# A decoder layer whose per-batch loop on one core is reordered: two of four output products are put into the next batch's first eight heads

## The chip, the core and the metric

The kernel runs on one core of one Trainium2 chip. The core has four computing engines with queues of their own: TensorE (PE in the profile, its weight loads PEld), VectorE (DVE), ScalarE (ACT) and GpSimd (POOL). SyncE (SP) issues most of the DMAs. Within a queue the order of the program is kept; between queues only semaphores order anything. The metric is the device time in microseconds: the median was 1512.42 us over three runs, from 1512.11 to 1512.97.

## The reference, cut to what matters

```python
# B, T, C = 8, 512, 256; H = 16 heads of D = 16; 8 experts, 2 of them per token
x = x + attn(layernorm(x))        # q, k by rope and an RMS norm; causal softmax; projection
x = x + xattn(layernorm(x), ctx)  # h = ctx[b] x^T (1024 x 512); a = gelu(h) * h; out = a^T ctx[b]
x = x + ffn(layernorm(x))         # sigmoid router, top 2 of 8 experts, and a shared expert
```

The change is in the first two lines and in the norm that leads to the third.

## The kernel before

Phase 1 runs the eight batches one after another (B = 8). Phase 2 is the shared expert and the routing, phase 3 the experts; neither is changed. In phase 1 every engine has a `begin(b, before)` and a `finish(b, more)`, called in a loop over seven batches: `finish(it)`, then `begin(it + 1, it)`. With b the batch at hand, n = b + 1 and a tile being 128 of the 512 tokens (NT = 4), a batch goes through five stretches, which the prediction calls A to E.

- **A**, heads 0 to 7 (`begin`). Per head h TensorE makes the transposed scores (`scoresT`, L1497, banks 0 to 2), ScalarE exponentiates them in two parts (`exponentials`, L1044), GpSimd masks the diagonal tiles (`causal`, L1287). In between TensorE makes the plain scores of head h + 8 (`scores`, L1473, banks 3 to 5), from which VectorE takes row maxima (`maxima`, L640), four instructions a head and a copy to half precision after each fourth head. These are transposed (`maxT`, L1484 on TensorE, L1036 on ScalarE) and put into the queries by a DMA of SyncE (L412); `scoresT` of a group of four heads waits for that DMA. The previous batch's tail also stands here: the third norm (`total3`, `spread3`, `norm3`, `xh_high` on ScalarE, L1057 to L1071; `minus_mean3`, `root3`, `xh_low` on GpSimd, L1247 to L1277), its transposes (`tr3`, L1567; `norm3_T`, L1075) and the router's product (`gate`, L1576). At the end comes `values(b, 0)` (L1511), the product of probabilities and values of four heads.
- **B**, heads 8 to 15 (first half of `finish`): the same without `scores`, then `values` 1 to 3, the first of which VectorE takes out (`take`, L655) and divides (`divide`, L663 to L668). Between them the next batch's query and key products (`qk`, L1435) of tiles 0 to 2 and value products (`v`, L1446) of tiles 0 and 1. Rope itself is four steps: `qk_out` on ScalarE (L997, L998), `rope_in` on VectorE (L571, L576), `rope_sin` and `rope_add` on GpSimd (L1266, L1273; only `root1`, L1235, the first norm's root, stands at head 13 of GpSimd's queue, and rope behind head 15), then `rope_root` (ScalarE, L1015, a square root), `rope_inverse` and `rope_norm` (VectorE, L584 to L590).
- **C**: `qk` of tile 3, projection (L1521), residual and second norm (L674, L544, L546, L549; `root2`, L1240 and L1242), their transposes (`tr2`, L1530).
- **D**: eight hidden products (`hidden`, L1547) with a GELU each (L1127) and a multiplication (`activate`, L685). Between them the next batch's queries and keys are built: `aug_high` (ScalarE, L1025), `aug_low` (VectorE, L599), `augT` (TensorE, L1461), `query_T` (VectorE, L610), `key_T` (ScalarE, L1031).
- **E**: the output product `xout` (L1557), per tile two parts of four row blocks; every row block is two records of the trace. After each part stands `scores` of one of the next batch's heads 0 to 7, and `residual2` (L689) adds the output to `res`. VectorE takes the maxima of heads 0 to 6 here; head 7 follows in A (EARLY = 7).

ScalarE keeps one table of functions loaded: exponential, square root and GELU have three different ones, and each change is an ACT_TABLE_LOAD in its queue.

All buffers are fixed. Before the change the activated hidden values (`act`) lie in the same memory as the probabilities, so that `begin` starts with

```python
pe.wait_ge(x2_ready, at(before, NT, NT))   # L1604: all four output tiles are added
```

## Time and profile before

| What | Value |
|---|---|
| median of the runs | 1512.42 us |
| the profiled execution | 1513.8 us, of which 1512.1 us are its span |
| mean granted TensorE clock in it | 0.949 of full |
| PE, DVE, ACT, POOL busy in the span | 1322.3, 938.8, 703.3, 699.6 us |
| phase 1 ends (first product of phase 2) | at 830.74 us |

A row of the timeline is one instruction, or several alike in succession ("x4"), with start, duration, engine, line, output and input; in brackets stands how long the engine had been idle and what released it. TensorE's durations overlap, as a product is in flight when the next is issued: what a product takes of the engine is the distance of starts.
### The profile page before, as it was taken

How to read it: one execution, taken by the hardware profiler on the slowest of the kernel's cores; microseconds unless marked ns; L12 is line 12 of the kernel's file. 1: busy time of each engine (PE TensorE's matmuls, PEld its weight loads, DVE VectorE, ACT ScalarE, POOL GpSimd, SP SyncE). 2: the span in 40 equal slices, each digit the busy share in tenths (PEclk: the TensorE clock that was granted, in tenths of full speed). 3: DMA queues.
4: the chain of work that ended last, by engine and by line, in shares of the span. 5: the costliest groups of instructions: out<-in, count | busy, mean ns of one | idle time of the engine just before them, and what ended most of it. 6: DMA issues, size and time to landing. Idle time of an engine off the chain costs nothing.

```text
span 1512.1 us, 32720 instructions
## 1 busy us (share of the span) xinstructions
PE 1322.3 (87%) x9538; PEld 885.5 (59%) x9539; DVE 938.8 (62%) x2466; ACT 703.3 (47%) x1373; POOL 699.6 (46%) x1263
## 2 busy tenths in 40 slices
PE   5689889998899988998876898896999999999993
PEld 3245445454454544545434565555888888888883
DVE  4869778597785976858731563534555565565561
ACT  2454666556655466564643565543232232332330
POOL 4262453624636246252433256753454554554551
PEclk8699999999999999999988999998999999999997
DMA  4000210201202012020221455552222222332234
GB/s 149 29 8 23 83 58 14 98 28 64 76 14 98 28 43 97 14 98 0 102 80 42 159 162 145 131 148 79 42 45 45 49 45 45 49 47 43 49 49 125
DMA packets 61774, 102.19 MB, mean 68 GB/s; under 512 B 7712, under 2 KB 51182, under 8 KB 59198
## 3 DMA queue, kind: packets, MB, share of 16 engines
q1 hardware_dynamic: 44685, 80.99, 16.5%
q0 software_dynamic: 17024, 20.53, 8.8%
q14 instruction: 48, 0.39, 0.1%
q8 instruction: 17, 0.28, 0.1%
HBM read 74.30 MB, written 31.60 MB: 70 GB/s over the span
## 4 chain that ended last, share of the span: by engine, by line
PE 62%; POOL 10%; ACT 8%; issue 7%; DVE 6%; DMA 4%; DVEq 0%; SPq 0%; ACTq 0%; POOLq 0%
PE ps L1787 14%; PE ps L1773 14%; PE ps L1547 8%; PE ps L1557 4%; PE ps L1511 4%; PE ps L1473 3%; PE ps L1497 3%; POOL slot_dram L1354 3%; PE ps L1435 3%; DMA work_region<-in_wu 3%; POOL weights_region L1266 2%; ACT weights_region L1044 2%; PE ps L1706 2%; PE ps L1461 2%; PE ps L1691 2%
## 5 line engine op out<-in xcount | busy, mean ns | idle before, releaser
L1212 ACT ACTIVATE work_region<-ps,bup 128x256 f32<-128x256 f32 x312 | 130.8, 470 | 320.1 <-PE ps L1773 315.9
L640 DVE CUSTOM_DVE_ANT_0 ps<-ps,work_region 128x512 f32<-128x512 f32 (+3 forms) x512 | 234.9, 521 | 32.6 <-PE ps L1473 30.0
L1787 PE MATMUL ps<-weights_region,work_region 128*128 x1872 | 219.0, 273 | 5.1 <-DVE work_region L958 0.5
L1287 POOL TENSOR_SCALAR_AFFINE_SELECT weights_region<-weights_region 128x128 f32<-128x128 f32 x512 | 140.3, 300 | 159.4 <-ACT weights_region L1044 155.2
L1773 PE MATMUL ps<-work_region,weights_region 128*128 128x256 f16 x1872 | 212.5, 274 | 1.1 <-DVE work_region L950 1.1
L1044 ACT ACTIVATE weights_region<-ps 128x512 f32<-128x512 f32 (+1 forms) x256 | 166.1, 701 | 81.0 <-PE ps L1497 78.1
L1787 PEld LDWEIGHTS ps<-weights_region,work_region 128*128 128x128 f16 x1872 | 177.0, 98 | 38.2 <-issue 16.7
L1773 PEld LDWEIGHTS ps<-work_region,weights_region 128*128 x1872 | 184.0, 98 | 23.4 <-issue 1.4
L1400 POOL DMA_INDIRECT res_dram<-work_region,g_dest x78 | 134.8, 1728 | 80.7 <-DVE work_region L972 62.9
L1473 PE MATMUL ps<-weights_region 128*128 128x512 f16 (+3 forms) x512 | 112.7, 315 | 22.2 <-DVE work_region L640 19.5
L1547 PE MATMUL ps<-work_region,weights_region 128*128 128x512 f32 x256 | 125.2, 637 | 4.2 <-ACT work_region L1052 4.2
L1497 PE MATMUL ps<-weights_region 128*128 128x384 f16 (+3 forms) x512 | 103.0, 307 | 24.2 <-ACT weights_region L1044 21.6
L1557 PE MATMUL ps<-weights_region 128*128 128x256 f32 x512 | 120.9, 381 | 0.0
L1691 PE MATMUL ps<-work_region,w_shared 128*128 128x512 f16 x384 | 98.5, 395 | 18.6 <-DMA work_region<-xt_dram 9.6
L878 DVE TENSOR_TENSOR work_region<-work_region 128x512 f16<-128x512 f32 x64 | 54.8, 857 | 94.5 <-ACT work_region L1188 93.9
L958 DVE TENSOR_TENSOR work_region<-work_region 128x512 f16<-128x512 f32 x156 | 108.0, 692 | 5.4
L966 DVE TENSOR_TENSOR work_region<-ps,work_region 128x512 f32<-128x512 f32 x39 | 27.0, 691 | 129.9 <-PE ps L1787 129.9
L1706 PE MATMUL ps<-w_shared,work_region 128*128 128x256 f16 x768 | 100.1, 279 | 2.7 <-DVE work_region L878 2.7
L1473 PEld LDWEIGHTS ps<-weights_region 128*128 128x128 f16 x512 | 45.9, 99 | 95.7 <-DVE work_region L640 64.8
L1557 PEld LDWEIGHTS ps<-weights_region 128*128 128x128 f32 x512 | 92.9, 190 | 10.6 <-issue 0.5
L1390 POOL DMA_INDIRECT work_region<-xh_dram,g_token x78 | 77.2, 990 | 46.2 <-POOL g_token L1386 33.8
L956 DVE CAST work_region<-work_region 128x512 f16<-128x512 f32 x156 | 66.6, 427 | 49.8 <-ACT work_region L1212 49.8
(165 smaller groups left out, 2072.2 us busy)
## 6 DMA issues: line engine op xcount, KB each, us to landing
work_region<-in_x SPq DMA_DIRECT2D x16, 512.0 KB, 3.6
weights_region<-in_ctx SPq DMA_DIRECT2D x8, 1024.0 KB, 6.4
weights_region<-in_ctxT SPq DMA_DIRECT2D x8, 1024.0 KB, 8.4
work_region<-in_wu SPq DMA_DIRECT2D x8, 1024.0 KB, 7.3
work_region<-in_wd SPq DMA_DIRECT2D x8, 1024.0 KB, 9.0
work_region<-in_xT SPq DMA_DIRECT2D x8, 512.0 KB, 5.0
x_dram<-work_region SPq DMA_DIRECT2D x8, 512.0 KB, 2.9
xh_dram<-work_region SPq DMA_DIRECT2D x8, 512.0 KB, 2.9
```

The costliest lines, as they stand in the source:

```text
L640: ins = nc.vector.tensor_tensor_reduce(ps[:, 3 + r, c:c + w], ps[:, 3 + r, c:c + w], mask[:, T - w:T], 1.0, -BIG, ALU.add, ALU.max, mx[:, ...
L1044: nc.scalar.activation(probs[:, g % 2, j, lo:hi], ps[:, 0:3, :].rearrange("p b c -> p (b c)")[:, lo:hi], ACT.Exp).then_inc(exp_done, 1)
L1212: nc.scalar.activation(m_gelu[:, q % 2, f % 2, :], ps[:, q, (f % 2) * MB:(f % 2 + 1) * MB], ACT.Gelu, bias=bup[:, bass.ds(e, 1), f:f + 1]. ...
L1287: ins = nc.gpsimd.affine_select(out=v, in_=v, compare_op=ALU.is_ge, fill=0.0, base=0, pattern=[[1, P]], channel_multiplier=-1)
L1400: nc.gpsimd.indirect_dma_start(res_dram, bass.IndirectOffsetOnAxis(g_dest[:, i:i + 1], 0), m_y[:, u, i, :], None, compute_op=ALU.add).then ...
L1473: ins = nc.tensor.matmul(ps[:, 3 + r, c:c + w], QT[:, h, i * P:(i + 1) * P], KT[:, h // 2, 0:w], start=True, stop=True)
L1497: ins = nc.tensor.matmul(flat[:, c:c + w], KT[:, h // 2, s * P:(s + 1) * P], QT[:, h, s * P:T], start=True, stop=True)
L1547: ins = nc.tensor.matmul(ps[:, HIDDEN_BANK[f], :], ctx_cols[:, k, f * P:(f + 1) * P], x2T[:, k, :], start=(k == 0), stop=(k == KC - 1))
L1557: ins = nc.tensor.matmul(ps[:, OUT_BANK[i], 0:C], act[:, f, i * P:(i + 1) * P], ctx_rows[:, f, :], start=(f == 0), stop=(f == NF - 1))
L1706: ins = nc.tensor.matmul(o, a[:, f % RING, i * P:(i + 1) * P], down[w][:, f, :], start=False, stop=(f == NF - 1 and n == 2), skip_group_ch ...
L1773: ins = nc.tensor.matmul(ps[:, f // 2, (f % 2) * MB:(f % 2 + 1) * MB], weights[:, 0, w, bass.ds(e, 1), c:c + P].rearrange("p o n -> p (o n)"),
L1787: ins = nc.tensor.matmul(ps[:, 4 + u, i * C:(i + 1) * C], a[:, f, i * P:(i + 1) * P], weights[:, 1, w, bass.ds(e, 1), f * C:(f + 1) * C].r ...
```

## The change

Nothing of the reference's arithmetic is left out. The tiles' orders and places change:

- `act` of the seven loop batches lies over `w_shared`, which phase 2 fills only after the last of them. `xout` of tiles 0 and 1 stays in E; tiles 2 and 3 go to A, a quarter of a tile (two row blocks) per head, into the two halves of bank 7. `begin` waits for two tiles only.
- In E stand `scores` of heads 3 to 7; those of heads 0 to 2 follow hidden products 5 to 7 in D. VectorE takes all eight heads' maxima before A (EARLY = 8).
- Of the third norm, tiles 0 and 1 stay on ScalarE; tiles 2 and 3 are made on VectorE (`moments3`: bn_stats and bn_aggr; `norm3`: one tensor_scalar). `tr3` of tiles 2 and 3 and `gate` go to heads 12 to 14 of B.
- Rope of the next batch's tiles 0 to 2 goes into B on all engines, with two `aug` steps on ScalarE and VectorE; `qk` of tile 3 stands behind head 15's scores. `augT` of tile 0 stands behind `values` 3, that of tile 1 behind `tr2` of tile 0.
- `maxT` uses bank 6 throughout; hidden products 4 to 7 use banks 0, 1, 2, 0 and wait for `act_ready` one to two products nearer.
- `finish(0)` and `begin(1)` are written out ahead of the loop. SyncE stores x2, xh and xt at group 3.

The diff, cut to its core (A to E are on four engines):

```diff
-        act = carve_o([P, NF, T], F32)
+        act_last = carve_o([P, NF, T], F32)
+        act_loop = w_shared[:].rearrange("p w h n -> p (w h n)").bitcast(F32).rearrange("p (f t) -> p f t", f=NF)
-        HIDDEN_BANK = (0, 1, 2, 5, 4, 3, 0, 1)
-        OUT_BANK = (2, 0, 1, 2)
-        MAX_BANK = (7, 7, 7, 6)
-        EARLY = 7
+        TR2_BANK = (4, 1, 2, 0)
+        HIDDEN_BANK = (0, 1, 2, 5, 0, 1, 2, 0)
+        OUT_AT = ((1, 0), (2, 0), (7, 0), (7, C))
+        QUARTERS = 4
+        EARLY = 8
@@ vector: begin
+                    if before is not None and h in (11, 15):
+                        residual2(before, 2 + h // 15)
+                        moments3(before, 2 + h // 15)
                     maxima(b, h)
-                    if before is not None and h == 14:
-                        router(before)
-                    if h == 13:
-                        take(b, 0)
+                take(b, 0)
@@ vector: finish
+                if before is not None:
+                    norm3(before, 2)
                 divide(b, 0)
+                if before is not None:
+                    norm3(before, 3)
                 if more:
                     norm1(n)
+                    rope_in(n, 0)
+                    rope_in(n, 1)
                 take(b, 1)
                 divide(b, 1)
+                if more:
+                    rope_in(n, 2)
+                    rope_inverse(n, 0)
+                    rope_norm(n, 0)
                 take(b, 2)
                 divide(b, 2)
                 if more:
-                    rope_in(n, 0)
-                    rope_in(n, 1)
+                    rope_inverse(n, 1)
+                    rope_norm(n, 1)
+                    aug_low(n, 0)
+                    rope_inverse(n, 2)
+                    rope_norm(n, 2)
+                    aug_low(n, 1)
+                if before is not None:
+                    router(before)
                 take(b, 3)
                 divide(b, 3)
+                if more:
+                    query_T(n, 0)
                 residual1(b, 0)
@@ scalar: finish
+                    if more:
+                        if h in (9, 10, 11):
+                            qk_out(n, h - 9)
+                        if h == 13:
+                            for i in range(3):
+                                rope_root(n, i)
+                        if h in (14, 15):
+                            aug_high(n, h - 14)
@@ gpsimd: finish
                     causal(b, h)
-                    if more and h == 13:
-                        root1(n)
+                    if before is not None:
+                        if h == 8:
+                            root3(before, 3)
+                        if h in (10, 11):
+                            xh_low(before, h - 8)
+                    if more:
+                        if h == 9:
+                            root1(n)
+                            rope_sin(n, 0)
+                        if h == 10:
+                            rope_add(n, 0)
+                        if h == 11:
+                            rope_sin(n, 1)
+                        if h == 12:
+                            rope_add(n, 1)
+                            rope_sin(n, 2)
+                        if h == 13:
+                            rope_add(n, 2)
@@ tensor: begin
+                    pe.wait_ge(x2_ready, at(before, NT, 2))
                 for h in range(CUT):
-                    transposed(b, h)
+                    scoresT(b, h)
+                    if before is not None:
+                        if h in (2, 4):
+                            tr3(before, h // 2 - 1, b)
+                        xout(before, 2 + h // QUARTERS, h % QUARTERS, act_loop)
+                    scores(b, h + AHEAD)
+                    if h in (1, 5):
+                        maxT(b, 1 + h // HG, before)
+                values(b, 0)
@@ tensor: finish
                 for f in range(NF):
                     hidden(b, f, more)
-                    if more and f in (2, 4, 6, 7):
-                        augT(n, (2, 4, 6, 7).index(f))
+                    if more:
+                        if f in (1, 3):
+                            augT(n, 2 + f // 2)
+                        if f == 5:
+                            ready(n, b)
+                        if f >= 5:
+                            scores(n, f - 5)
```

## Rows read from the trace of the kernel before

**Rows 1.** Windows of one batch: stretches A, B, C, D and E.
```profile
345.65:364.46 18.81, 15.07 (x132) 6.84 (x132) 13.62 (x60) 14.86 (x28) 10.55 (x36) 1.00 0.23 85
364.46:389.56 25.10, 22.82 (x164) 9.49 (x160) 13.49 (x43) 14.08 (x23) 14.24 (x43) 0.93 0.30 105
389.56:401.54 11.98, 8.70 (x40) 6.05 (x37) 8.48 (x23) 6.01 (x14) 8.58 (x18) 1.00 0.24 87
401.54:421.37 19.83, 17.74 (x97) 9.48 (x97) 19.08 (x36) 13.55 (x24) 4.81 (x6) 1.00 0.00 1
421.37:441.20 19.83, 19.63 (x108) 14.61 (x106) 17.25 (x66) 7.21 (x19) 4.74 (x13) 1.00 0.00 1
```
**Rows 2.** Timeline of TensorE: end of B, then three pieces of E.
```profile
387.27 2.36 PE L1511 MATMUL ps<-weights_region 128*32 128x512 f32 x32 [0.74 <-POOL weights_region L1287]
...
423.90 1.89 PE L1557 MATMUL ps<-weights_region 128*128 128x256 f32 x8
425.63 0.71 PE L1473 MATMUL ps<-weights_region 128*128 128x512 f16 x4
426.18 1.89 PE L1557 MATMUL ps<-weights_region 128*128 128x256 f32 x8
```
**Rows 3.** Timeline of VectorE: one head of maxima, the first norm (B), then D.
```profile
365.24 0.67 DVE L640 CUSTOM_DVE_ANT_0 ps<-ps,work_region 128x512 f32<-128x512 f32 x1
...
367.06 0.69 DVE L640 CUSTOM_DVE_ANT_0 ps<-ps,work_region 128x512 f32<-128x512 f32 x1
...
373.10 1.41 DVE L557 BATCH_NORM_STATS2 work_region<-work_region 128x6 f32<-128x256 f32 x4
...
375.26 0.16 DVE L565 TENSOR_SCALAR work_region<-work_region 128x4 f32<-128x4 f32 x1
...
404.15 0.68 DVE L571 TENSOR_TENSOR weights_region<-ps,work_region 128x512 f32<-128x512 f32 x1
...
405.35 1.01 DVE L599 TENSOR_TENSOR work_region<-weights_region,work_region 128x256 f16<-128x256 f32 x2
...
407.12 1.84 DVE L599 TENSOR_TENSOR work_region<-weights_region,work_region 128x256 f16<-128x256 f32 x2
...
410.09 0.23 DVE L584 TENSOR_SCALAR work_region<-work_region 128x32 f32<-128x32 f32 x1
...
411.35 0.68 DVE L685 TENSOR_TENSOR weights_region<-ps,weights_region 128x512 f32<-128x512 f32 x1
411.95 1.38 DVE L610 COPY weights_region<-ps 64x1024 f16<-64x1024 f16 x2
413.36 0.76 DVE L599 TENSOR_TENSOR work_region<-weights_region,work_region 128x256 f16<-128x256 f32 x2
```
**Rows 4.** Timeline of GpSimd: end of B and start of C, and one step in D.
```profile
382.69 2.03 POOL L1235 TENSOR_TENSOR work_region<-work_region 128x4 f32<-128x4 f32 x2
384.67 1.85 POOL L1287 TENSOR_SCALAR_AFFINE_SELECT weights_region<-weights_region 128x128 f32<-128x128 f32 x6
...
387.19 1.70 POOL L1266 TENSOR_TENSOR weights_region<-weights_region,work_region 128x128 f32<-128x128 f32 x4
388.96 1.27 POOL L1273 TENSOR_TENSOR weights_region<-weights_region 128x512 f32<-128x512 f32 x1
...
407.16 1.52 POOL L1273 TENSOR_TENSOR weights_region<-weights_region 128x512 f32<-128x512 f32 x1
```
**Rows 5.** Timeline of ScalarE: four exponential parts (two heads), and a table load.
```profile
379.31 2.71 ACT L1044 ACTIVATE weights_region<-ps 128x512 f32<-128x512 f32 x4 [0.27 <-PE ps L1497]
...
406.73 1.28 ACT L1127 ACT_TABLE_LOAD   x1
```
**Rows 6.** Timeline of GpSimd: xh_low of a tile in A.
```profile
347.52 0.67 POOL L1277 TENSOR_TENSOR work_region<-work_region 128x256 f16<-128x256 f32 x1 [1.15 <-ACT work_region L1071]
```
**Rows 7.** Timeline of TensorE: the last batch's projection, and the end of phase 1.
```profile
774.37 5.41 PE L1521 MATMUL ps<-work_region,weights_region 128*128 128x256 f32 x16 [3.15 <-DVE weights_region L668]
...
826.57 0.59 PE L1567 MATMUL ps<-identh,work_region 128*128 128x128 f16 x4 [12.04 <-ACT work_region L1075]
```

459 lines of the change are left out of this document (247 added, 212 removed).

## The prediction, made before the changed kernel ran

> **What bounds the kernel now.** I read the windows of one batch, cut where the code's stretches begin, and then each engine's timeline in them. The change touches only phase 1, so the batch is what counts. Its five stretches are 18.81, 25.10, 11.98, 19.83 and 19.83 us, together 95.55, and their limits differ [rows 1]. In A TensorE is busy 15.1 of 18.8 us: it waits for exponentials and maxima by turns. In B it is busy 22.8 of 25.1, at a mean clock of 0.93: a seventh of the stretch, 3.5 us, runs at the lower of the two levels and takes some 1.75 us more than at the upper. C is a chain over three engines. In D VectorE is busy 19.1 of 19.8 us: it is the bound there, and TensorE has slack. In E TensorE is busy 19.6 of 19.8, but VectorE is at 17.3, so that what is taken from TensorE alone gives at most 2.6 us before VectorE takes over. The reader is to see that a stretch's cost is set by its fullest engine, that GpSimd is half empty everywhere and ScalarE nearly so, and that the change moves work from D and E, where two engines are full, to A and B, where gaps are.
>
> **D and E.** Taken from TensorE: half of the output products, four parts of four row blocks. A part takes 425.63 − 423.90 = 1.73 us, so 6.9 us leave E. A head's scores take 426.18 − 425.63 = 0.55 [rows 2]; all eight heads still stand in D and E. Left to TensorE in both is about 28 us. Taken from VectorE: rope of three tiles and two aug steps, and two of four residuals. What stays, from the distances of starts [rows 3]: one rope_in 1.20 (404.15 to 405.35); inverse and norm of one tile 1.26 (410.09 to 411.35); eight activations of 0.60 (411.35 to 411.95), 4.8; three query copies of 1.41 (411.95 to 413.36), 4.2; two aug steps of 0.76, 1.5; eight heads of maxima of 1.8 (365.24 to 367.06, with a router step between), 14.5, of which one head is new here; two copies to half precision and two residuals, about 1.6. Sum 29.1, more than TensorE's 28. I followed the four queues through the new order by hand. VectorE starts this list 1.0 us before D, as the last norm of C is done then. It waits 4.8 us: 1.9 for the first GELU, since ScalarE now has a square root's table and then the GELU's, 1.28 each [rows 5], ahead of it; 0.7 at tile 3's aug step; the rest in small pieces at hidden products 5 to 7 and at the output products. TensorE leaves E 2.2 us before VectorE is through. That gives 29.1 − 1.0 + 4.8 − 2.2 = 30.7 us against 39.66: −9.0 a batch, seven times, −63. Even without any wait it would be 25.9, and TensorE's own 28 is then the bound, so this term lies between −7 and −11.5 us.
>
> **A.** Per head TensorE has two score products of 0.55 and a quarter output product of 0.87, together 1.97 us; VectorE's head is 1.8 [rows 2, 3], ScalarE's 1.3 (2.71 for two heads, overlapped [rows 5]) and a norm step. The three are close, and the waits between them are what A's 3.7 us of gaps are. Eight heads with a tenth of exchange each come to 16.6; values 0 is 2.3; two transposes of the norm and two of the maxima are 1.0, taken as the nearest, a quarter to a half of a score product each; the first head waits 0.9 for the maxima of head 7. That is 20.8; my walk through the queues gave 20.7, against 18.8: +1.9, seven times, +13. From the other side: 6.9 us of products, less A's 3.7 of gaps, less about 1 for the router and a transpose that leave, is +2.2. Bounds: 0, and the whole +6.9 if nothing is covered.
> SyncE: the stores of the previous batch, which stood at groups 1 and 2, are now behind group 3's queries, the last of them behind xh_low of head 11 and tr3 of head 13. Behind them waits the load of `res`, which is needed at the projection some 12 us later, and the loads of x, needed a batch later. A landing takes a few us; I cost this at nothing, and at the excess over 12 us if it isn't so.
>
> **B.** Here the sum turns. GpSimd gets root1, rope_sin and rope_add of three tiles and two xh_low between the masks of heads 8 to 15, and values 3 needs the mask of head 15, which is behind all of them. Its list from root1 on [rows 4, 6]: root1 2.0; three rope_sin of 1.77 (387.19 to 388.96), 5.3; three rope_add of 1.27, 3.8; masks of six heads, 6 of 1.15 (six selects take 1.85, a head has four; I take a little less, as those waited), 6.9; two xh_low of 0.65, 1.3. Sum 19.2. It starts when norm1's variance is there: head 8's scores 0.55, exponentials 1.3, mask 1.2, then root3 of tile 3 with norm3 on VectorE, 1.3 (half of root1's two powers of 1.0, and a tensor_scalar), then norm1 itself 2.3 (373.10 to 375.42 [rows 3]). That is 6.6 us in which GpSimd mostly waits, because norm3 stands ahead of norm1 in VectorE's queue. Behind the list 0.2 and values 3, 2.3 (a product of this kind took 2.36, overlapped [rows 2]). So 28.3 us.
> To this comes a collision. In D an aug step took 1.84 us where it takes 0.76 [rows 3], in the same microseconds in which a rope_add took 1.52 and not 1.27 [rows 4]: two VectorE instructions with two inputs from SBUF cost GpSimd 0.25. In the new B nine such instructions (two divisions, three norms, four aug halves) meet a GpSimd without gaps: 9 times 0.125, 1.1 us. B is then 29.4 against 25.1, +4.3, in batches 1 to 6: +26. Batch 0 has no previous batch's steps and gets +1, the last has no rope and stays. TensorE's work in B is at most 23 us with qk of tile 3, and ScalarE's, with two more table loads and two aug steps, some 21: both have cover, also for a stretch at the lower clock, which costs B nothing more. Bounds for B: 25.1 (no growth, if masks slip between) and 36.6 (below).
> The Trainium skill, "SBUF — State Buffer", section on the two separate sides of SBUF, says that the port pair that VectorE and GpSimd share is an exclusive lock, held for the whole instruction, and names VectorE instructions with two SBUF inputs as takers. By that rule GpSimd would be held for each instruction's full length; its time stands with the rivals.
>
> **C, the clock and the end.** C loses qk of tile 3, gets two augT and one query copy. They stand in gaps: TensorE waits there for VectorE's take and for the norm. The chain stays; +0.1, seven times, +1. ScalarE's first value copy waits for values 3, as before. TensorE is idle some 3 to 5 us at B's end while GpSimd finishes. In the last batch 3.15 us of idling stood ahead of a projection of 5.41 us [rows 7], where its 16 records would take 3.5 to 3.6 at the pace of E's output product (8 in 1.73 [rows 2]): 1.8 us, which I put down to the lower clock. I charge a third of it per batch, +4 in all; between 0 and 12. At the end of phase 1 TensorE sat idle 12.04 us for the third norm, tile after tile through ScalarE and GpSimd [rows 7]. Now two tiles go through VectorE beside it, and the four transposes follow together: I get 5.5 us less; bounds 0 and 8.
> Two more batch bodies are written out, on five queues; they run once each, and I cost their fetching at nothing.
>
> **Sum.** −63 (D, E) +13 (A) +27 (B) +1 (C) +4 (clock) −5.5 (end) = −23.5. Against the profiled execution's 1513.8 us (span 1512.1 and 1.7 around it) that is 1490.3; the median of the runs is 1.4 us lower, so I forecast 1488.9 us for the median.
>
> **Rivals.** What a measurement of this kernel can tell from no change is about 0.2%, 3 us.
> 1. GpSimd isn't the bound of B. For it: the masks are short, and GpSimd was busy only 14.2 of 25.1 us there. Against: the list of 19.2 us is in order, and head 15's mask is its last. B would stay 25.1: 27 us more gain, 1462.
> 2. The port is held for each instruction's full length. The nine are three norms of the size of an activation, 0.68, and six instructions of 0.4, the size of half an aug step: 4.4 in all, where I put 1.1 [rows 3]. +3.3 times six: +20, 1509. For it: the aug step beside rope_add was itself held up by more than a microsecond. Against: GpSimd lost a quarter of a microsecond then, not 0.8. This is where the skill's rule leads.
> 3. Slower: in B rope runs in series with the heads. Exponentials of head 14 stand behind the square roots of three tiles, which need rope_in of tile 2; that is behind take 1, norm1 and norm3 on VectorE. I count 4.2 us of slack there. Without any overlap the three tiles' VectorE steps (3 times 2.46, and 1.5 of aug) and two table loads add 11.5 to 25.1: 36.6, +7.2 a batch over my B, six times: 1532. It decides from about 4.5 us over my B on (26.5 us in all), so from 8 to 9 us of lag at rope_in of tile 2.
> 4. The move doesn't do what it says: the output products in A are not covered and lengthen it by their whole 6.9 rather than 1.9; +5.0 seven times, 1524. Against: A's gaps of 3.7 us are of the same kind as E's were, and TensorE's head of 1.97 is hardly longer than VectorE's.
>
> **How the numbers follow.** My forecast, 1478 to 1502, gets 0.60; rival 1 0.13; rival 2 0.12, half of it within 0.2%; rival 3 0.11; rival 4 0.04. The range must reach towards rivals 1 and 2 and leaves out 3, 4 and a part of 1: 1466 to 1514 holds about 0.8. It also takes in the unsure ends of D and E (−2.5 or +2 us, seven times). Faster by over 0.2%: 0.60 + 0.13 + 0.06, 0.79; within 0.2%: 0.07; slower: 0.14.
>
> **What would show each step.** In the profile after: a period of about 92 us between the load of one batch's `res` and the next; D and E together near 31 us with VectorE over 90% busy in them; A near 21 with TensorE over 90%; B near 29 with GpSimd almost without gaps from root1 to head 15's mask, and values 3 released by GpSimd; five table loads a batch. If B is near 25, rival 1 holds; if rope_sin or rope_add are longer by over half a microsecond on average, rival 2; if the exponentials of heads 14 and 15 wait behind L1015's line, rival 3; if TensorE has gaps of 3 us or more in A in spite of the products, rival 4. The forecast is wrong at its root if VectorE isn't the bound of D and E.

## The result, and the profile after

The changed kernel takes 1506.77 us (median of 20 runs, 1500.30 to 1517.51), the kernel before 1512.41 beside it: a ratio of 0.9964, 95% interval 0.9951 to 0.9977. The direction was forecast, the size was not: 5.6 us were won of 23.5, and 1506.77 lies outside the 1478 to 1502 that the forecast held to. The profiled execution has a span of 1505.0 us against 1512.1, 7.1 less.

The windows of the batch that [rows 1] shows, after the change. The columns are length, then the busy time of TensorE, its weight loads, VectorE, ScalarE and GpSimd, then the granted clock, the DMA share and GB/s; the stretches are A, B, C, D with the first product of E, and the rest of E.

```profile
342.98:364.16 21.18, 20.70 (x145) 12.29 (x145) 18.59 (x81) 13.57 (x24) 10.98 (x38) 1.00 0.00 1
364.16:395.42 31.26, 25.81 (x192) 12.16 (x188) 19.89 (x48) 21.69 (x38) 24.83 (x57) 0.89 0.40 135
395.42:407.07 11.65, 8.51 (x64) 7.14 (x65) 9.65 (x24) 5.24 (x12) 3.54 (x9) 1.00 0.24 89
407.07:427.00 19.93, 18.66 (x79) 9.16 (x80) 15.31 (x38) 11.11 (x16) 0.99 (x1) 1.00 0.00 1
427.00:438.63 11.63, 10.32 (x54) 6.93 (x53) 10.69 (x46) 4.39 (x10) 2.20 (x6) 1.00 0.00 0
sum 95.65, PE 84.00 PEld 47.68 DVE 74.12 ACT 55.99 POOL 42.54; mean PE 16.80 PEld 9.54 DVE 14.82 ACT 11.20 POOL 8.51
```

The period is 95.65 where it was 95.55: a loop batch gains nothing. D and E fell from 39.66 to 31.56; A rose from 18.81 to 21.18 and B from 25.10 to 31.26, and they hand all of it back. Set against the forecast (a value per batch is the difference of this one batch, times the batches it applies to; the loop batches' periods agree within 0.3 us, but for the first, 0.9 longer):

| term | forecast, us | found, us |
|---|---|---|
| D and E, seven batches | -63 | -56.7 (-8.1 each) |
| A, seven | +13 | +16.6 (+2.4 each) |
| B, batches 1 to 6, with the clock's +4 | +30 | +36.9 (+6.15 each) |
| batch 0 up to its hidden products | +1 | +4.2 |
| B of the last batch | 0 | -3.6 |
| C, seven | +1 | -2.3 (-0.33 each) |
| end of phase 1 | -5.5 | -5.5 |
| rest of the program | 0 | +2.8 |
| sum | -23.5 | -7.6 (span: -7.1) |

The largest misses are B's +6.9 and that of D and E, +6.3; then come A's +3.6, batch 0's +3.2 and the rest's +2.8, against -3.6 in the last batch and -3.3 in C. The rest of the program wasn't changed, and what its 2.8 us are was not looked into. B's anatomy is in TensorE's timeline of its second half (columns: start, duration, engine, line, operation; in brackets the idle time before it and what ended it):

```profile
377.37 0.40 PE L1652 MATMUL ps<-identh,work_region 128*128 128x128 f16 x4 [2.25 <-POOL work_region L1333]
377.60 1.82 PE L1521 MATMUL ps<-work_region 128*128 128x256 f32 x4
...
387.45 1.02 PE L1510 MATMUL ps<-work_region 128*128 128x512 f32 x2
391.36 4.06 PE L1598 MATMUL ps<-weights_region 128*32 128x512 f32 x32 [2.89 <-POOL weights_region L1343]
396.30 1.05 PE L1540 MATMUL ps<-identh,work_region 128*128 128x128 f16 x16 [0.88 <-issue]
397.19 1.08 PE L1521 MATMUL ps<-work_region 128*128 128x256 f32 x4
398.11 3.62 PE L1608 MATMUL ps<-work_region,weights_region 128*128 128x256 f32 x16
...
407.07 3.69 PE L1627 MATMUL ps<-work_region,weights_region 128*128 128x512 f32 x8 [0.54 <-ACT work_region L1091]
```

Values 3 (L1598) is released by GpSimd's mask and then takes 4.06 us; in [rows 2] it took 2.36. The windows ahead of it, over it and behind it say why: the granted clock is 0.58 in it.

```profile
387.45:391.36 3.91, 1.02 (x3) 0.20 (x2) 3.70 (x10) 3.11 (x7) 3.78 (x9) 1.00 0.00 0
391.36:395.42 4.06, 4.06 (x32) 1.44 (x32) 1.78 (x5) 0.77 (x2) 1.99 (x4) 0.58 0.00 0
395.42:398.11 2.69, 1.81 (x21) 1.74 (x22) 2.53 (x5) 1.56 (x3) 0.00 (x0) 1.00 0.00 0
```

GpSimd's list, from root1 (L1285) on, without gaps to the masks of heads 14 and 15 (L1343, x8):

```profile
371.69 2.01 POOL L1285 TENSOR_TENSOR work_region<-work_region 128x4 f32<-128x4 f32 x2 [2.56 <-DVE work_region L575]
373.65 1.70 POOL L1322 TENSOR_TENSOR weights_region<-weights_region,work_region 128x128 f32<-128x128 f32 x4
375.30 1.21 POOL L1343 TENSOR_SCALAR_AFFINE_SELECT weights_region<-weights_region 128x128 f32<-128x128 f32 x4
...
379.32 0.66 POOL L1333 TENSOR_TENSOR work_region<-work_region 128x256 f16<-128x256 f32 x1
...
382.58 1.27 POOL L1329 TENSOR_TENSOR weights_region<-weights_region 128x512 f32<-128x512 f32 x1
383.82 1.68 POOL L1322 TENSOR_TENSOR weights_region<-weights_region,work_region 128x128 f32<-128x128 f32 x4
385.46 1.54 POOL L1343 TENSOR_SCALAR_AFFINE_SELECT weights_region<-weights_region 128x128 f32<-128x128 f32 x4
386.97 1.27 POOL L1329 TENSOR_TENSOR weights_region<-weights_region 128x512 f32<-128x512 f32 x1
388.20 3.03 POOL L1343 TENSOR_SCALAR_AFFINE_SELECT weights_region<-weights_region 128x128 f32<-128x128 f32 x8
```

So B is 7.53 us to root1, 19.54 of list (371.69 to 391.23), 0.13, and 4.06 of values 3: 31.26. The end of phase 1, where [rows 7] shows 12.04 us of idling; the last row is phase 2's first product (830.74 before):

```profile
815.31 0.58 PE L1652 MATMUL ps<-identh,work_region 128*128 128x128 f16 x4 [4.69 <-ACT work_region L1119]
816.66 0.59 PE L1652 MATMUL ps<-identh,work_region 128*128 128x128 f16 x4 [0.77 <-ACT work_region L1119]
...
820.83 4.77 PE L1788 MATMUL ps<-work_region,w_shared 128*128 128x512 f16 x12 [0.74 <-DVE onesh L838]
```

### The profile page after: what moved, and what is told of

Read it like the earlier page. It is cut to its first block, busy times and chain, and to the rows that moved or that the text cites. A ratio compares the mean times of both kernels' runs of the same rounds, so it can differ in the third digit from the quotient of the medians.

```text
span 1505.0 us, 32516 instructions
## 1 busy us (share of the span) xinstructions
PE 1312.2 (87%) x9538; PEld 888.5 (59%) x9539; DVE 959.3 (64%) x2514; ACT 700.8 (47%) x1307; POOL 695.3 (46%) x1231
## 4 chain that ended last, share of the span: by engine, by line
PE 56%; DVE 13%; POOL 10%; issue 8%; ACT 5%; DMA 4%; DVEq 0%; SPq 0%; ACTq 0%; POOLq 0%
PE ps L1884 14%; PE ps L1870 14%; PE ps L1638 6%; PE ps L1552 4%; PE ps L1627 4%; PE ps L1598 3%; POOL slot_dram L1425 3%; DVE ps L650 3%; DMA work_region<-in_wu 3%; PE ps L1580 2%; POOL weights_region L1343 2%; PE ps L1803 2%; PE ps L1788 2%; POOL weights_region L1322 2%; POOL weights_region L1432 1%
## 5 line engine op out<-in xcount | busy, mean ns | idle before, releaser
L1343 POOL TENSOR_SCALAR_AFFINE_SELECT weights_region<-weights_region 128x128 f32<-128x128 f32 x512 | 148.5, 318 | 118.6 <-ACT weights_region L1085 115.6
L1627 PE MATMUL ps<-work_region,weights_region 128*128 128x512 f32 x256 | 119.4, 607 | 4.1 <-ACT work_region L1091 4.1
L919 DVE TENSOR_TENSOR work_region<-work_region 128x512 f16<-128x512 f32 x64 | 58.2, 911 | 97.4 <-ACT work_region L1238 96.5
L1638 PE MATMUL ps<-weights_region,w_shared 128*128 128x256 f32 x448 | 112.4, 384 | 0.0
L999 DVE TENSOR_TENSOR work_region<-work_region 128x512 f16<-128x512 f32 x156 | 108.0, 692 | 5.4
L1598 PE MATMUL ps<-weights_region 128*32 128x512 f32 (+3 forms) x1024 | 88.0, 491 | 22.9 <-POOL weights_region L1343 22.8
L1580 PE MATMUL ps<-weights_region 128*128 128x384 f16 (+3 forms) x512 | 98.2, 309 | 6.9 <-ACT weights_region L1085 6.3
```

Of the source, the lines that this page charges most:

```text
L1343: ins = nc.gpsimd.affine_select(out=v, in_=v, compare_op=ALU.is_ge, fill=0.0, base=0, pattern=[[1, P]], channel_multiplier=-1)
L1598: ins = nc.tensor.matmul(ps[32 * j:32 * j + 32, 6, s * P:T], vaug[:, s, HG * g + j, :], probs[:, g % 2, j, c:c + w], start=(s == 0), stop= ...
L1627: ins = nc.tensor.matmul(ps[:, HIDDEN_BANK[f], :], ctx_cols[:, k, f * P:(f + 1) * P], x2T[:, k, :], start=(k == 0), stop=(k == KC - 1))
L1638: ins = nc.tensor.matmul(ps[:, bank, c:c + C], act[:, f, i * P:(i + 1) * P], ctx_rows[:, f, :], start=(f == 0), stop=(f == NF - 1), skip_g ...
```

## The experiments

The theory after the result: B is GpSimd's list, and around it two things that the sum had not priced, the lower clock in values 3 (1.7 us) and VectorE's loop edge ahead of the list (1 to 2 us). The rivals are that something else (ScalarE, VectorE) is nearly as late as the list, and that the lower clock is only a symptom. Ratios are to the kernel before, which was timed beside each; the changed kernel stands at 0.9964. Where a text gives a release ("25.05 us after scoresT of head 8"), it is that of the batch whose rows are shown.

**1. Keep TensorE busy ahead of values 3 (e1_warm).**
```diff
+                if more:
+                    pe.wait_ge(cos_ready, at(n, NT, 3))
+                    for _ in range(12):
+                        nc.tensor.matmul(ps[:, 4, :], QT[:, 0, 0:P], KT[:, 0, :], start=True, stop=True)
                 values(b, NG - 1)
```

> The changed kernel with twelve unused TensorE products (128x512, half precision, bank 4) ahead of values 3, in the time in which TensorE waits there for head 15's mask. Theory 1 (the lower clock level after that wait costs values 3 its 1.7 us per batch): values 3 takes 2.4 instead of 4.06 us, the period of a batch falls from 95.65 to about 94.0, the kernel is some 11 us faster than the changed one. Rival (the clock falls for another reason, or what follows values 3 waits for VectorE anyway): values 3 stays near 4 us or the period stays within 0.3 us of 95.65.

1494.54 us (1494.25 to 1496.94), ratio 0.9896 (0.9867 to 0.9925): twelve products whose result nobody reads make the program 12 us faster than the changed kernel by the medians, 10 by the ratios. First the start of D one batch earlier, then B's end:
```profile
305.09 5.39 PE L1627 MATMUL ps<-work_region,weights_region 128*128 128x512 f32 x8 [0.54 <-ACT work_region L1091]
...
381.91 2.75 PE L1724 MATMUL ps<-weights_region 128*128 128x512 f16 x12
385.71 2.36 PE L1598 MATMUL ps<-weights_region 128*32 128x512 f32 x32 [1.04 <-POOL weights_region L1343]
```
ScoresT of head 8 (358.50) stands 27.21 us before values 3, as in the changed kernel (364.16 to 391.36, 27.20): the release is the same, only the product is shorter. The first row shows where part of the gain is lost again: the first hidden products take 5.39, 6.74 and 5.39 us rather than 3.7 in three of the six loop batches. Little of that is on the path: from the first hidden product to the next batch's values 0 it is 50.5 us where they take 3.7, 51.1 where they take 5.39 (52.5 with 6.74), as TensorE's later wait of 0.9 us for VectorE's aug step goes.

**2. root1 behind rope_add of tile 0 (e2_order).**
```diff
                         if h == 9:
-                            root1(n)
                             rope_sin(n, 0)
                         if h == 10:
                             rope_add(n, 0)
+                            root1(n)
```

> The changed kernel with one step moved on GpSimd: root1 stands behind rope_add of tile 0 instead of ahead of rope_sin of tile 0, so that GpSimd need not wait for norm1 before its rope list. Theory 2 (the in-order GpSimd list is the bound of heads 8 to 15): the list starts near 369.6 where it started at 371.7, xh_low of tile 2 comes before TensorE asks for it, its wait of 2.25 us ahead of tr3 goes, and B falls by 2 to 2.5 us to about 29; period about 93.4, the kernel some 13 us faster than the changed one. Rival (the chain ScalarE root, VectorE inverse and norm, aug_high, exponentials of head 15 is the bound): values 3 is released within 0.7 us of where it was, counted from the stretch's start.

1504.87 us, ratio 0.9954 (0.9933 to 0.9975), the periods 95.6 to 95.8 us as after the change, but for one. Values 3 was released 2.15 us earlier (25.05 after scoresT of head 8) and nothing came of it. The last row is of the next batch:
```profile
393.75 4.49 PE L1598 MATMUL ps<-weights_region 128*32 128x512 f32 x32 [3.49 <-POOL weights_region L1343]
399.13 1.87 PE L1540 MATMUL ps<-identh,work_region 128*128 128x128 f16 x16 [0.89 <-issue]
400.79 1.95 PE L1521 MATMUL ps<-work_region 128*128 128x256 f32 x4
...
489.36 2.36 PE L1598 MATMUL ps<-weights_region 128*32 128x512 f32 x32 [3.48 <-POOL weights_region L1343]
```
Against the changed kernel's rows above: values 3 is 0.43 longer, the transposes of aug 0.82, the products for v 0.87, together 2.1 us, the whole gain. The granted clock is 0.50 in the first and 0.51 in the other two. Earlier in B TensorE now waits for at most 0.43 us at a time (the 2.25 us in front of tr3 are gone), and its one long wait is 3.49 us. In the batch of the last row the same wait, 3.48 us, was followed by a values 3 of 2.36; the transposes and the v products behind it were fast too, and the next values 3 came 91.84 us later rather than 95.7. So the clock is what ate the order's 2.15 us, and the length of the wait alone does not decide whether it falls.

**3. VectorE's loop turned (e3_edge).** The loop's body now ends behind rope_in of tile 2, where VectorE waits for ScalarE anyway, and no longer between take 0 and norm3 (`head` is the first part of `finish`, up to there).
```diff
+            head(1, True, 0)
-            with dve.Fori(1, B - 1) as it:
+            with dve.Fori(1, B - 2) as it:
                 finish(it, True, it - 1)
                 begin(it + 1, it)
+                head(it + 1, True, it)
... (the batches behind the loop are written out in the same order)
```

> The changed kernel with VectorE's loop turned: the loop body ends behind rope_in of tile 2, so that the jump back falls into VectorE's wait for the square roots and no longer between take 0 and the third norm of tile 2. Theory 3 (the 2.0 us between take 0 and norm3 is the loop's edge, not a wait for GpSimd): norm3 of tile 2 follows take 0 within 0.2 us, norm1 ends 1.2 to 1.4 us earlier (then bound by root3 of tile 3), root1 starts as much earlier, and the period falls by 1.0 to 1.4 us, the kernel by 5 to 8 us. Rival (that time is a wait for root3): the gap stays, and nothing moves.

1501.44 us, ratio 0.9942 (0.9918 to 0.9965), 3 us below the changed kernel by the ratios where 5 to 8 were expected, and their intervals overlap. So a gain in time over the changed kernel is not shown; what the gap is can be seen in VectorE's timeline, first of the changed kernel, then of this one:
```profile
364.83 0.71 DVE L665 STREAM_TRANSPOSE weights_region<-ps 128x512 f32<-128x512 f32 x1
367.69 0.41 DVE L712 TENSOR_SCALAR work_region<-work_region,mv 128x256 f32<-128x256 f32 x1 [2.16 <-POOL work_region L1309]
```
```profile
365.76 0.71 DVE L665 STREAM_TRANSPOSE weights_region<-ps 128x512 f32<-128x512 f32 x1
366.39 0.37 DVE L712 TENSOR_SCALAR work_region<-work_region,mv 128x256 f32<-128x256 f32 x1
...
368.75 0.53 DVE L712 TENSOR_SCALAR work_region<-work_region,mv 128x256 f32<-128x256 f32 x1 [1.36 <-POOL work_region L1320]
```
The 2.16 us are the loop's edge: the trace names GpSimd's root3 as their releaser, but the norm that waits is tile 2's, whose root is from A, and with the edge elsewhere it follows the transpose at once. Of the 2.16 only 0.9 come back (values 3 is released 26.3 us after scoresT of head 8), since root3 of tile 3 is then what the second norm waits for. TensorE waits 3.6 us ahead of values 3 here; it took 3.6 to 4.5 us in five loop batches and 2.36 in one.

**4. A shorter list (e4_masks).** It leaves out the causal mask of three of the four diagonal tiles of heads 8 to 15, so its output differs there.

> The changed kernel with three of the four masks of each head from 8 on left out (the diagonal tiles of those heads stay unmasked). It takes some 6.5 us off GpSimd's list in B. Theory 2 (GpSimd's list is the bound): values 3 is released 2 us or more earlier, as far as the next bound, the exponentials of head 15, lets it; period 92.5 to 94. Rival (the exponentials of head 15, queued behind aug_high of tile 0, are nearly as late as GpSimd): the release moves by 1 to 2 us only, and GpSimd has gaps of 5 us or more in B.

1470.3 us (one run, before 1510.69). Values 3 comes 22.99 us after scoresT of head 8 and takes 2.36; the second row is the first hidden product of the same batch:
```profile
373.16 2.36 PE L1600 MATMUL ps<-weights_region 128*32 128x512 f32 x32 [0.55 <-POOL weights_region L1345]
...
387.45 5.25 PE L1629 MATMUL ps<-work_region,weights_region 128*128 128x512 f32 x8 [0.54 <-ACT work_region L1091]
```
The release is 4.2 us earlier: GpSimd's list is the bound of B, and the next one lies 4.2 us below. No values 3 is slow in a loop batch, but three of the six first hidden products are (5.13, 5.25 and 5.30 us), and the last batch's values 3 takes 4.02. So the slow stretch comes back here too, without any unused product. The program is 36 us below the changed kernel's 1506.8: six times the release's 4.2 and values 3's 1.7 are 35 of them.

**5. The order with TensorE kept running (e5_warm_order).** The edits of 1 and 2.

> Twelve unused products ahead of values 3, and root1 behind rope_add of tile 0 (the edits of e1_warm and e2_order together). e2_order released values 3 2.15 us earlier than the changed kernel, yet its period stayed 95.65: values 3, the transposes of aug and the products for v behind it ran longer there (4.49, 1.87, 1.95 us against 4.06, 1.05, 1.08). Theory: that is the lower clock alone, following a longer wait of TensorE. Then with the engine kept running the order's 2.15 us come back: 2.15 x 6 = 13 us below e1_warm's 1494.5, so about 1482, period about 92.4. Rival: something in the stretch behind values 3 comes later because root1 does (rstd1 for the value copies): then no better than e1_warm, 1494.

1482.72 us, ratio 0.9803 (0.9777 to 0.983), periods of 92.36 to 93.75. The order's 2.15 us per batch are there once the clock doesn't take them: run 2's lost gain is settled. Five first hidden products are slow.

**6. Another form beside GpSimd (e6_two_in).** In the changed kernel one small VectorE instruction takes nine times what it takes elsewhere, while rope_add and rope_sin run on GpSimd (rows of 382.58 and 383.82 above):
```profile
383.48 2.14 DVE L594 TENSOR_SCALAR work_region<-work_region 128x32 f32<-128x32 f32 x1 [5.70 <-ACT work_region L1056]
...
388.56 0.24 DVE L594 TENSOR_SCALAR work_region<-work_region 128x32 f32<-128x32 f32 x1
```
```diff
-                link(nc.vector.tensor_scalar(qk_ss[:, i, :], qk_ss[:, i, :], eps1[:, i:i + 1], None, ALU.add),
+                link(nc.vector.tensor_tensor(qk_ss[:, i, :], qk_ss[:, i, :], eps1[:, i:i + 1].to_broadcast([P, 2 * H]), ALU.add),
```

> The changed kernel with the addition in rope_inverse made by a tensor_tensor with a broadcast second input in place of a tensor_scalar with one, the same arithmetic. In the changed kernel the first of them took 2.14 us where the others take 0.23, while rope_add and rope_sin ran back to back on GpSimd. Theory: that form waits for GpSimd's two-input instructions to stop, a two-input form on VectorE does not; so the first takes under 0.6 us here, the exponentials of head 15 start 1 to 1.8 us earlier, and the time stays within 3 us of the changed kernel's 1506.8, as GpSimd's list is what values 3 waits for. Rival: ScalarE's chain to the exponentials of heads 14 and 15 is the bound: 1.8 x 6 = 11 us less, 1496. If the first still takes 2 us, the form is not the cause.

1504.35 us, ratio 0.9949 (0.9924 to 0.9973). The form is not the cause; VectorE's row, then GpSimd's beside it:
```profile
382.79 1.77 DVE L594 TENSOR_TENSOR work_region<-work_region 128x32 f32<-128x32 f32 x1 [6.07 <-ACT work_region L1056]
```
```profile
381.52 1.28 POOL L1329 TENSOR_TENSOR weights_region<-weights_region 128x512 f32<-128x512 f32 x1
382.75 1.69 POOL L1322 TENSOR_TENSOR weights_region<-weights_region,work_region 128x128 f32<-128x128 f32 x4
```
Both forms end when GpSimd's run of two-input instructions does: 384.56 against 384.44 here, 385.62 against 385.50 after the change. This one is shorter because it was issued later in that run. The exponentials of head 15 came no earlier for it (23.8 us after scoresT of head 8 in both), so the run says nothing about ScalarE as a bound.

**7. rope_add on VectorE (e7_add).**
```diff
             def rope_norm(b, i, add=False):
+                if add:
+                    dve.wait_ge(sin_ready, at(b, NT, i + 1))
+                    dve.wait_ge(cos_ready, at(b, NT, i + 1))
+                    nc.vector.tensor_tensor(qk_cos[:, i, :], qk_cos[:, i, :], qk_sin[:, i, :], ALU.add).then_inc(rope_ready, 1)
... (called with add=True for tiles 0 to 2; GpSimd's three rope_add go)
```

> The changed kernel with rope_add of tiles 0 to 2 on VectorE, right ahead of rope_norm. GpSimd's list to head 15's mask gets 3 x 1.27 = 3.8 us shorter, VectorE gets 3 x 0.8 = 2.4 more, in a stretch where it idles 11 us. Theory (the list bounds B): values 3 is released 3.8 us earlier, 23 us over six batches, and the wait before it gets shorter, which may bring back up to 1.7 us of clock more per batch: 1474 to 1484. Rival (ScalarE or the chain over VectorE is nearly as late): under 1 us a batch, 1501 or more.

1492.7 us, ratio 0.9881 (0.9855 to 0.9907): 12 us better than the changed kernel, where 23 or more were expected. Both sides of the expectation missed. The list became shorter, but GpSimd then waited for ScalarE's exponentials of head 15:
```profile
381.90 2.14 POOL L1347 TENSOR_SCALAR_AFFINE_SELECT weights_region<-weights_region 128x128 f32<-128x128 f32 x4 [0.91 <-ACT weights_region L1089]
```
ScalarE works without a gap from the square root's table load (375.84) to the end of these exponentials (382.44), so it is the bound there. And the four selects of this row take 2.14 us rather than 1.02, beside VectorE's moved addition, its norm and an aug step. Values 3 is released 25.70 us after scoresT of head 8, 1.5 earlier rather than 3.8; in the other loop batches it is 0.4 to 2.2 us earlier. The transposes of aug now wait 1.79 us for VectorE's take, which was 0.88. The rest is clock: values 3 takes 2.36 behind waits of 1.7 to 1.9 us, three first hidden products are slow.

**8. All of these together (e8_all).** Edits 1, 3, 6, 7, with root1 behind rope_sin of tile 0.

> All together: the twelve unused products, rope_add of tiles 0 to 2 on VectorE, root1 behind rope_sin of tile 0, VectorE's loop cut behind rope_in of tile 2, the two-input form in rope_inverse. e4_masks showed values 3 23.0 us after scoresT of head 8 where the changed kernel has 27.2, with a shorter list of GpSimd: that is where the next bound lies. Theory: 4.2 x 6 for the list, 1.7 x 7 for the clock and 1.2 x 7 for the loop's edge less what overlaps, 1506.8 - 25 - 12 - 5 = 1465, give or take 6. Rival: the new additions on VectorE and the two-input forms slow GpSimd or come late: 1480 or more.

1481.34 us, ratio 0.9797 (0.9768 to 0.9826): the rival's number, but not for its reason. TensorE is now the bound of B. From scoresT of head 8 to the end of values 3 it is busy 25.25 of 26.38 us, and the 2.75 us of unused products stand on the path:
```profile
357.75:384.13 26.38, 25.25 (x204) 11.73 (x200) 18.89 (x49) 21.36 (x38) 19.80 (x52) 1.00 0.47 160
```
The first hidden products are slow in all six loop batches; their window:
```profile
396.53:401.75 5.22, 5.22 (x9) 2.17 (x10) 3.07 (x8) 4.18 (x5) 0.98 (x1) 0.67 0.01 4
```

**9. TensorE kept busy in C as well (e9_all_c, e11_warm_c).** The edit below on top of 8, with eight unused products ahead of values 3 rather than twelve, and on top of 5.
```diff
                 for i in range(1, NT):
                     tr2(b, i)
+                    if more and before is not None:
+                        if i == 1:
+                            pe.wait_ge(x2T_ready, at(b, NT, 1))
+                        for _ in range((0, 5, 4, 3)[i]):
+                            nc.tensor.matmul(ps[:, 4, :], xT3[:, 0, 0:P], xT3[:, 1, :], start=True, stop=True)
```

> e8_all with eight unused products instead of twelve ahead of values 3 (there TensorE went from them to values 3 without a gap, and the mask it needs was ready 0.5 us earlier), and with five, four and three more behind the transposes of tiles 1 to 3 in C. In e8_all the first hidden products took 5.3 to 5.4 us in all six loop batches, where the changed kernel, which has its slow stretch at values 3, took 3.7: the stretch at the lower clock had moved, not gone. Theory: kept busy in C as well TensorE stays at the upper clock: 1.7 x 6 + 0.5 x 6 = 13 us less, 1468. Rival: the slow stretch turns up at a third place or the unused products lengthen C: 1478 or more.

> e5_warm_order with the same twelve unused products in C and nothing else. Its first hidden products were slow (5.3 to 6.6 us instead of 3.7) in five of seven batches. Theory: 1.7 x 5 = 8.5 us less than e5_warm_order, 1474. Rival (C lengthened, or the slow stretch moves again): 1481 or more.

1476.37 us (0.9792, 0.9759 to 0.9825) and 1477.84 us (0.9804, 0.9769 to 0.9839). The medians are 5 us below those of their parents, but the kernel before was itself 4.7 us faster beside them, and the ratios are the parents' (0.9797 and 0.9803). In e11_warm_c no values 3 and no first hidden products are slow in a loop batch; in e9_all_c the slow stretch shows up once more, at a third place:
```profile
383.17 1.61 PE L1550 MATMUL ps<-identh,work_region 128*128 128x128 f16 x16 [2.07 <-DVE weights_region L669]
384.58 2.02 PE L1531 MATMUL ps<-work_region 128*128 128x256 f32 x4
```
That batch's period is 93.21 (368.60 to 461.82 between the loads of `res`) where the others are 91.4 to 91.6: there the slow stretch costs 1.7 us. At the first hidden products, which both expectations priced at 1.7 us, it costs less, 0.6 us a batch in run 1. That is one reason why so little was won; that the edit moves the median at all is not shown.

**10. One size changed: rope of two tiles in B (e10_two_tiles).**
```diff
                         if h == 12:
                             rope_add(n, 1)
-                            rope_sin(n, 2)
-                        if h == 13:
-                            rope_add(n, 2)
                 if more:
+                    rope_sin(n, 2)
+                    rope_add(n, 2)
                     rope_sin(n, 3)
```
and VectorE's inverse and norm of tile 2 behind norm2, ScalarE's aug step behind its copies.

> The changed kernel with rope of two tiles, not three, among heads 8 to 15: GpSimd's rope_sin and rope_add of tile 2 stand behind head 15's mask, VectorE's inverse and norm of tile 2 behind norm2, ScalarE's aug step behind the transposes' copies. GpSimd's list is 1.77 + 1.27 = 3.0 us shorter, VectorE has 1.26 more in D, where it idles over 5 us. Theory (the list in B was the mis-sized stretch, D and E have room): -3.0 x 6 + (0 to 1.3) x 6, 1506.8 - 18 + 4 = 1493, between 1488 and 1497. Rival (the tile costs D and E what it gives B): 1502 or more.

1487.91 us, ratio 0.9869 (0.9836 to 0.9902). That is 0.95% below the changed kernel's ratio, 14 us, as expected, and with no unused work in it. The end of its B, on GpSimd and on TensorE, then a transpose of aug in the next batch's D:
```profile
382.14 0.54 POOL L1343 TENSOR_SCALAR_AFFINE_SELECT weights_region<-weights_region 128x128 f32<-128x128 f32 x2 [0.94 <-ACT weights_region L1085]
...
383.92 2.36 PE L1597 MATMUL ps<-weights_region 128*32 128x512 f32 x32 [1.31 <-POOL weights_region L1343]
...
502.00 1.07 PE L1539 MATMUL ps<-identh,work_region 128*128 128x128 f16 x16 [2.37 <-DVE work_region L609]
```
The number came as expected, its terms did not. Values 3 comes 24.85 us after scoresT of head 8, 2.35 earlier rather than 3.0, as GpSimd now waits 0.94 us for the exponentials of head 15. Behind waits of 1.2 to 1.7 us it takes 2.36 in every loop batch, some 1.7 less, which the expectation had not counted. And D and E did not have the room: from the first hidden product to the next batch's values 0 it is 52.0 us (52.4 in one batch) where the changed kernel has 50.5, 1.5 more where 0 to 1.3 were allowed. Four of the six first hidden products are slow again (5.32 to 6.74 us), but with 5.39 the batch is no longer than with 3.70: the tile moved to VectorE makes TensorE wait 2.37 us where that product was fast (the last row) and 0.73 to 0.80 where it took 5.3 or 5.4. The third tile in B was still the one too many.

**11. Two tiles and TensorE kept busy (e12_two_warm).** Edit 10, with edit 2, eight unused products ahead of values 3 and those of 9 in C.

> e10_two_tiles with root1 behind rope_add of tile 0, eight unused products ahead of values 3 and twelve in C. In e10_two_tiles values 3 still waited 1.3 us for GpSimd, two transposes waited 2.2 and 0.8 us for xh_low, and the first hidden products were slow (5.3 us or more for 3.7) in four of six loop batches. Theory (GpSimd's list and the clock are the two costs left in B and D): 1.3 x 6 for the list at most and 1.7 x 4 for the clock, so 1474 to 1481. Rival (TensorE's own work is the bound of B by now, and the slow stretch only moves, as in e9_all_c): 1484 or more.

1479.95 us, ratio 0.9808 (0.9784 to 0.9833): 0.6% below 10 and at the upper end of what was expected. What was left is in D, where aug of tile 3 now comes late:
```profile
312.24 1.89 PE L1539 MATMUL ps<-identh,work_region 128*128 128x128 f16 x16 [2.37 <-DVE work_region L609]
313.92 4.44 PE L1626 MATMUL ps<-work_region,weights_region 128*128 128x512 f32 x8
```
The third tile's VectorE work makes the wait of 2.37 us that run 10 had behind its fast first hidden products; here they are all fast, the wait stands in all six loop batches, and in three of them the lower clock follows it (1.07 and 3.65 us elsewhere). These three need 53.6 to 53.7 us from the first hidden product to the next values 0, the others 52.0. Both theories hold in part: the list and the clock were costs, and the slow stretch moved once more.

## Why the forecast was wrong

The step that failed is **B**, and in it two terms. B was 31.26 us where the forecast had 29.4: +1.7 for values 3 at the lower clock, +0.93 for the start of the list, -0.8 for the list itself. A second step came out near in size but was named too simply: what bounds **D and E**. A and batch 0 add smaller shares.

**Values 3 at its upper-clock price.** The forecast had TensorE idling 3 to 5 us at B's end, saw in [rows 7] what such idling did to the next product (1.8 us), and then charged a third of it per batch, 4 us in all, and said that the lower clock costs B nothing. The wait was 2.89 us and the price 1.2 to 1.7 us in each of the eight batches: 3.51 in batch 0, 3.97, 4.06, 4.06, 4.03, 4.00 and 3.87 in the loop, 3.89 in the last, where 2.3 was counted and 2.36 is the upper-clock figure: 12.5 us in all where 4 were charged, at the end of the forecast's own bounds of 0 and 12. Run 1 shows it by taking it away; run 2 shows it by losing an earlier release to it in five loop batches and keeping the release in the sixth, where values 3 took 2.36. "A stretch at the lower clock costs B nothing" holds for the products ahead of the wait (the v product at 377.60 takes 1.82 us rather than 1.08 and the release stays where run 1, without it, has it), and not for the one that ends B. The kernel before had a slow stretch as well, early in B, seen as the 0.93 of [rows 1].

**The start of the list.** 6.6 us were forecast to norm1's variance and 7.53 found. The missing 0.93 is VectorE's loop edge, which stands between take 0 and the norms: with the edge elsewhere values 3 is released 0.9 us earlier (run 3).

**The list itself** was near: 19.54 us against 19.2 and 1.1. Its work is 17.8 us, shorter than counted in nearly every part, and what VectorE adds to the masks 1.7. Forecast and found agree that GpSimd runs without a gap and releases values 3; rival 1 falls by run 4, in which a shorter list alone moves the release. That ScalarE is nearly as late was not seen: runs 7 and 10 found it, after 1.5 and 2.35 us of relief.

**The port.** Rival 2 priced full-length holds of GpSimd at 4.4 us, the forecast at 1.1. The masks at 385.46 and 388.20 take 1.54 and 3.03 us where undisturbed ones take 1.02 for four, so 0.5 and 1.0 more, and 0.2 at 375.30: 1.7 in all. So 1506.8 is close to rival 2's 1509 by chance: its mechanism has 0.6 of its 3.3 us a batch. Within the list rope_sin and rope_add are not longer; there VectorE came second and waited. Behind the list rope_sin of tile 3 came second, 0.15 us after an aug step, and took 1.99 us rather than 1.68:
```profile
392.21 1.99 POOL L1322 TENSOR_TENSOR weights_region<-weights_region,work_region 128x128 f32<-128x128 f32 x4 [0.98 <-ACT weights_region L1039]
```
The Trainium skill, "SBUF — State Buffer", section "Who interferes with whom", says that whoever issues first has the shared pair for the whole instruction and the other blocks. The trace agrees that the second one pays, VectorE's 2.14 us at 383.48 and GpSimd's 1.99 at 392.21, and shows more than one instruction's length: the 2.14 us outlast rope_add and the four instructions of rope_sin behind it. In run 7, where no rope_add stands there, the same VectorE instruction took 0.35.

**D and E**: 30.7 forecast, 31.56 found; over seven batches that is 6.3 us. The forecast named VectorE as the bound, over 90% busy, and called itself wrong at its root if that weren't so. VectorE is at 82% (15.31 + 10.69 of 31.56), TensorE at 92% (18.66 + 10.32), so by the busy share TensorE is the fuller one. The sign did not fit the forecast's own sum, which has 29.1 - 1.0 - 2.2 = 25.9 us of VectorE's work in 30.7, 84%; 26.0 were found. What the sum missed is waiting: 5.6 us for VectorE where 4.8 were counted, with 29.0 us of TensorE's work for 28. TensorE's own 2.6 us of waits are nearly all for VectorE, and one tile's work more on VectorE made this path 1.5 us longer (run 10). So D and E are bound by the exchange between the two, not by VectorE alone. **A**: 21.18 for 20.8, TensorE at 98%; of the 6.9 us of products 2.4 are paid, nearest to the count from the other side (6.9 less the gaps, +2.2), and rival 4 does not hold. **Batch 0** cost 4.2 for 1: it has nearly the same list in B (only the previous batch's steps are missing) and pays 3.51 us for values 3 too; **the last batch**'s B won 3.6 where nothing was counted; what did it was not tried. **The end of phase 1** came out as forecast. SyncE's later load of `res` cost nothing, as forecast: it was issued at 380.99, and the addition that reads it waited 0.27 us at 399.2, for the projection's product. Rival 3 does not hold: ScalarE waits 0.68 us for rope_norm of tile 0 ahead of the exponentials of head 15, in the cover of GpSimd's list.

Taken together: the period was to be about 92 us and is 95.65. Values 3 at the lower clock is the one large term that was mis-sized, and the loop's edge, D and E, A and batch 0 err the same way.

## What to carry to other kernels

When a change makes an engine wait on purpose, price the instruction behind the wait at the lower clock first, and look whether it is on the path: here that alone was up to 1.7 us a batch, more than any single collision, and in five of six loop batches earlier release by better order gave nothing until the wait was filled. Where another engine's work covers it, as behind the first hidden products, the same slow stretch cost 0.6 us or nothing. Moving work into a half-empty stretch pays only up to the in-order list that the stretch's last consumer waits for; try the move one size smaller (two tiles rather than three gave 14 us, though by other terms than expected). And mark where each engine's loop edge falls: it moves with a rewritten queue, though no line of work does.

## What the runs showed of the hardware

- Unused products on an idle TensorE made the whole program faster: 1506.8 to 1494.5 us. The slow stretch then tends to return at another wait: behind values 3, at the first hidden products (5.1 to 6.7 us for 3.7), in the aug transposes. It does so with a shorter list or a smaller move too (runs 4 and 10). The same 0.97, 0.78 and 0.54 us of waits ahead of the hidden products were followed by 3.70 us in one batch and 5.39 in another of e1_warm, so one cannot read from those waits alone which it will be. Nor from a single one: 3.48 us in run 2 were followed by 2.36 us in one batch and 4.5 in five, and the last batch's wait of 1.76 us by 3.89 after the change and 2.36 in run 1, which has no unused products in that batch.
- A VectorE instruction of 0.23 us with 128x32 elements took 2.14 (1.77 to 3.13 over the loop batches of the changed kernel) beside GpSimd's rope_add and rope_sin, until about the end of their run; a form with two inputs took 1.77. Against affine selects the price falls on GpSimd: 0.5 us beside one rope_norm, 1.0 beside a rope_norm and an aug step. An instruction of GpSimd that comes second pays as well: rope_sin of tile 3 took 1.99 us for 1.68 behind an aug step. Which VectorE forms are held, and why a run of several GpSimd instructions isn't broken, is open.
- VectorE's loop edge took 2.16 us of VectorE's time, 0.9 of them on the path, and the trace gave it another engine's name as releaser.
